# Two graph layers and a router: the first twelve destination tiles are normalised among the products of the other thirteen

## The diff under test

The second half of each layer gets work for destination tiles 13 to 24, whose sums the first half has completed. After `take_half(0)` VectorE makes their variances, ScalarE takes the Sqrt after the fourth widening of the second half, and VectorE makes their factors. Then a loop of five turns of four source tiles goes on with widenings and column sums as before, and in each turn handles one pair of the twelve tiles: VectorE normalises the two tiles and applies g and beta after the first of the four (`affine`), ScalarE applies Silu after the third (`silu`), and in layer 1 VectorE adds the pair to X and takes statistics at the fourth (`add_to_x`). The sixth pair is done after the loop.

The tail handles tiles 0 to 12 only, in chunks of 5, 4 and 4. `Logits` gets a list that maps a position in its order to a tile: layer 1 turns tiles 13 to 24 first, without a wait for X, and ScalarE's copies of them are put between the normalisations and Silus of the tail; then follow tiles 0 to 12. The experts' blocks, the loads and TensorE's products are not edited.

```diff
-    def __init__(self, k, stack, layer, chunks_):
+    def __init__(self, k, stack, layer, chunks_, tiles):
...
+        def turn(p):
+            n = self.tiles[p]
             for c, part in self.chunks:
                 if n == part.start:
                     pe.wait_ge(x_ready, c + 1)
-            wait_if(pe, self.tT_ready, n - 1)
+            wait_if(pe, self.tT_ready, p - 1)
...
     def scalar(self, act, part):
         for n in range(part.start, part.stop):
+            p = self.tiles.index(n)
+            act.wait_ge(self.turned, p + 1)
...
+    FIRST, EARLY = HALVES[0]
+    AHEAD, TURNS = 4, (NT - 5) // 4
+    PAIRS = EARLY // 2
...
-                with act.Fori(0, NT // 4) as i:
+                def silu(p):
+                    act.wait_ge(shifted, p + 1)
+                    act.activation(R[:, pair(p), :], R[:, pair(p), :], ACT.Silu).then_inc(silu_done, 1)
+
+                for g in range(NT, NT + AHEAD):
+                    widen(g, g % RING, g % 2, 64 * (g // RING + 1))
+                act.wait_ge(var_ready, 1)
+                act.activation(small[:, 4, :], k["VAR"][:, FIRST:FIRST + EARLY], ACT.Sqrt,
+                               bias=k["EPSC"][:, 0:1]).then_inc(std_ready, 1)
+                with act.Fori(0, TURNS) as i:
                     for c in range(4):
-                        g = NT + 4 * i + c
-                        widen(g, (NT + c) % RING, (NT + c) % 2, 64 * (i + (NT + c) // RING + 1))
+                        g = NT + AHEAD + c
+                        widen(g + 4 * i, g % RING, g % 2, 64 * (i + g // RING + 1))
+                        if c == 2:
+                            silu(i)
                 widen(2 * NT - 1, (2 * NT - 1) % RING, (2 * NT - 1) % 2, 64 * ((2 * NT - 1) // RING + 1))
+                for p in range(TURNS, PAIRS):
+                    silu(p)
...
+                def affine(p):
+                    for r in range(2):
+                        tile = R[:, at(FIRST + 2 * p + r), :]
+                        normalise(dve, k, tile, tile, FIRST + 2 * p + r).then_inc(normed, 1)
+                    dve.wait_ge(normed, 2 * p + 2)
+                    wide_rows = [P, 2, D]
+                    dve.tensor_tensor(R[:, pair(p), :], R[:, pair(p), :], brows[:, 1:2, :].to_broadcast(wide_rows),
+                                      ALU.mult).then_inc(scaled, 1)
+                    dve.wait_ge(scaled, p + 1)
+                    dve.tensor_tensor(R[:, pair(p), :], R[:, pair(p), :], brows[:, 2:3, :].to_broadcast(wide_rows),
+                                      ALU.add).then_inc(shifted, 1)
+
+                def add_to_x(p):
+                    dve.wait_ge(silu_done, p + 1)
+                    dve.tensor_tensor(X[:, pair(p), :], X[:, pair(p), :], R[:, pair(p), :], ALU.add).then_inc(x_ready, 1)
+                    dve.wait_ge(x_ready, p + 1)
+                    for r in range(2):
+                        dve.bn_stats(ST[:, at(FIRST + 2 * p + r), :], X[:, at(FIRST + 2 * p + r), :])
+
+                dve.wait_ge(spread, EARLY)
+                early_variance()
+                dve.wait_ge(w_in, 32)
+                for g in range(NT, NT + AHEAD):
+                    add_up(g, 1, g % 2)
+                early_factors()
+                with dve.Fori(0, TURNS) as i:
+                    for c in range(4):
+                        if c == 3 and layer == 1:
+                            add_to_x(i)
+                        g = NT + AHEAD + c
+                        add_up(g + 4 * i, 1, g % 2)
+                        if c == 0:
+                            affine(i)
...
-            chunks_ = [(c, slice(5 * c, 5 * c + 5)) for c in range(NT // 5)]
+            late = HALVES[1][1]
+            chunks_ = [(c, slice(lo, hi)) for c, (lo, hi) in enumerate(((0, 5), (5, 9), (9, late)))]
+            order = list(range(late, NT)) + list(range(late))
...
+                normed_chunk(chunks_[0][1])
+                turned_early(0, 2)
+                normed_chunk(chunks_[1][1])
+                turned_early(2, 4)
+                silu_chunk(*chunks_[0])
+                normed_chunk(chunks_[2][1])
+                turned_early(4, 8)
+                silu_chunk(*chunks_[1])
+                turned_early(8, EARLY)
+                silu_chunk(*chunks_[2])
                 if layer == 1:
-                    logits.scalar(act, chunks_[-1][1])
+                    for _, part in chunks_:
+                        logits.scalar(act, part)
                     logits.finish(act)
```

More of the change, by code:

```diff
@@ L1320 @@
 class Logits:
-    def __init__(self, k, stack, layer, chunks_):
+    def __init__(self, k, stack, layer, chunks_, tiles):
         nc = k["nc"]
-        self.k, self.layer, self.chunks = k, layer, chunks_
+        self.k, self.layer, self.chunks, self.tiles = k, layer, chunks_, tiles
         tag = f"logits{layer}_"
@@ L1396, in ffn @@
         chunks_ = [(c, slice(lo, hi)) for c, (lo, hi) in enumerate(((0, 6), (6, 12), (12, 17), (17, 22), (22, NT)))]
-        logits = Logits(k, s, 0, chunks_)
+        logits = Logits(k, s, 0, chunks_, list(range(NT)))
         block = s.enter_context(nc.Block())
@@ L2024, in gnn_layer, with pair @@
             cleared, biased = sem("sums_cleared"), sem("bias_added")
+            small = sb("ln_small", [P, 5, EARLY])
+            var_ready, std_ready = sem("early_var"), sem("early_std")
+            normed, scaled, shifted = sem("early_normed"), sem("early_scaled"), sem("early_shifted")
+            silu_done, x_ready, spread = sem("early_silu"), sem("early_x"), sem("spread")
             block = s.enter_context(nc.Block())
+            def pair(p, n=2):
+                return at(FIRST + 2 * p, n)
             def slot_of(h, j):
@@ L2129, in spread_of @@
                         dve.wait_ge(r_ready, h * HALVES[0][1] + j + 1)
-                        dve.bn_stats(ST[:, lo + j, :], R[:, lo + j, :])
+                        dve.bn_stats(ST[:, lo + j, :], R[:, lo + j, :]).then_inc(spread, 1)
                     dve.wait_ge(biased, NT)
@@ L2157, in _, with early_variance @@
                 take_half(0)
[L2158 to L2162, removed]
+                def early_variance():
+                    st = ST[:, FIRST:FIRST + EARLY, :]
+                    msum, diff, m2, sq = (small[:, j, :] for j in range(4))
+                    link(dve.tensor_tensor(msum, st[:, :, 1], st[:, :, 4], ALU.add))
+                    link(dve.tensor_tensor(diff, st[:, :, 1], st[:, :, 4], ALU.subtract))
+                    link(dve.tensor_tensor(m2, st[:, :, 2], st[:, :, 5], ALU.add))
+                    link(dve.tensor_tensor(sq, diff, diff, ALU.mult))
+                    link(dve.tensor_scalar(m2, m2, 1.0 / D, None, ALU.mult))
+                    dve.scalar_tensor_tensor(out=k["VAR"][:, FIRST:FIRST + EARLY], in0=sq, scalar=0.25, in1=m2,
+                                             op0=ALU.mult, op1=ALU.add).then_inc(var_ready, 1)
@@ new lines, in _ @@
+                for g in range(NT, NT + AHEAD):
[9 more added lines that the diff above has]
+                            affine(i)
+                for p in range(TURNS, PAIRS):
+                    affine(p)
@@ L2163, in _ @@
+                add_up(2 * NT - 1, 1, 1)
+                if layer == 1:
+                    for p in range(TURNS, PAIRS):
+                        add_to_x(p)
                 take_half(1)
@@ L2281, in normed_chunk, with turned_early, silu_chunk @@
                     ins.then_inc(normed, 1)
[L2283 to L2286, removed]
+                def turned_early(lo, hi):
+                    if layer == 1:
+                        logits.scalar(act, slice(late + lo, late + hi))
+                def silu_chunk(c, part):
                     act.wait_ge(shifted, c + 1)
                     act.activation(R[:, part, :], R[:, part, :], ACT.Silu).then_inc(silu_done, 1)
-                    if layer == 1 and c:
-                        logits.scalar(act, chunks_[c - 1][1])
+                normed_chunk(chunks_[0][1])
[8 more added lines that the diff above has]
+                silu_chunk(*chunks_[2])
                 if layer == 1:
-                    logits.scalar(act, chunks_[-1][1])
+                    for _, part in chunks_:
+                        logits.scalar(act, part)
                     logits.finish(act)
```

29 lines of the change are left out of this document (17 added, 12 removed).

## What the kernel has to compute

```python
def _gnn_layer(x, row, col, W, b, g, beta):
    agg = jax.ops.segment_sum(x[col], row, num_segments=n)
    deg = jnp.maximum(jax.ops.segment_sum(ones, row, num_segments=n), 1.0)[:, None]
    h = (x + agg / deg) @ W.T + b
    mu = jnp.mean(h, axis=-1, keepdims=True)
    var = jnp.mean(jnp.square(h - mu), axis=-1, keepdims=True)
    return jax.nn.silu((h - mu) * jax.lax.rsqrt(var + EPS) * g + beta)
...
x = x + _L1_gnn_ref(_layernorm(x, axis=-1), ...)          # two such layers
x = x + _L1_ffn_ref(_layernorm(x, axis=-1)[None], ...)    # router: logits = xt @ Wr + br, then experts
```

## Where the time went without the edit

| | us |
|---|---|
| median of 3 runs | 2809.07 (2808.21 to 2824.49) |
| profiled run | 2811.28 |
| its span, first to last instruction | 2809.5 |
| mean granted TensorE clock of the span | 0.923 of 2.4 GHz |
| layer 0: products of both halves, about | 1594 to 1907 |
| layer 0: tail | 1919.6 to 1941.4 |
| layer 1: products of both halves, about | 1941.6 to 2249.6 |
| layer 1: tail with router | 2262.0 to 2307.5 |

### Its profile

One profiled execution on the slowest core, in us unless ns is written; L12 is line 12 of the kernel. 1 busy time (PEld: TensorE's weight loads), 2 busy tenths in 40 slices (PEclk: granted clock), 3 DMA queues, 4 the chain that ended last, 5 costly groups with the idle time before them and its releaser, 6 DMA issues. The chain is left out here.

```text
span 2809.5 us, 49979 instructions
## 1 busy us (share of the span) xinstructions
PE 2291.3 (82%) x10903; PEld 1803.6 (64%) x10904; DVE 1475.0 (53%) x2939; ACT 1228.3 (44%) x2503; POOL 720.7 (26%) x720
## 2 busy tenths in 40 slices
PE   2788876888888885997378399994999944999995
PEld 1344443666666663886367288883888843888885
DVE  7799975889898986334623644434001064111113
ACT  1799933777777771223233132223222241222221
POOL 0000012777777760002273311000110005102013
PEclk9899997999999998998589699996999956999998
DMA  5412222777777760000266322211222104656555
GB/s 199 195 74 76 76 83 89 208 213 212 213 212 213 212 183 36 1 0 4 85 200 185 107 67 69 71 55 54 71 67 73 49 2 173 218 192 220 191 206 178
DMA packets 183896, 353.27 MB, mean 126 GB/s; under 512 B 55347, under 2 KB 138728, under 8 KB 179112
## 3 DMA queue, kind: packets, MB, share of 16 engines
q1 hardware_dynamic: 138328, 206.94, 22.6%
q0 software_dynamic: 45520, 145.80, 18.2%
HBM read 275.32 MB, written 77.31 MB: 126 GB/s over the span
## 5 line engine op out<-in xcount | busy, mean ns | idle before, releaser
L2200 PE MATMUL gnn_p<-gnn_y,gnn_counts_wide 128*128 (+1 forms) x2500 | 553.0, 381 | 2.7 <-DVE R_kept L2135 2.5
L2200 PEld LDWEIGHTS gnn_p<-gnn_y,gnn_counts_wide 128*128 128x128 f32 x2500 | 472.5, 191 | 69.1 <-DVE R_kept L2135 6.8
L856 POOL DMA_INDIRECT kv_pair<-kv,gather_idx x448 | 427.9, 955 | 150.4 <-issue 101.2
L2071 ACT CAST gnn_counts_wide<-gnn_counts 128x1664 f32<-128x1664 uint16 x100 | 157.9, 1579 | 421.4 <-PE gnn_p L2200 403.7
L956 PE MATMUL p_edge_q<-QX_kept,onehot_turned 128*128 x904 | 264.2, 415 | 62.1 <-ACT onehot_turned L919 55.7
L1923 ACT ACTIVATE experts_hidden<-experts_p_hidden,experts_pack 128x256 f32<-128x256 f32 x290 | 134.3, 473 | 341.5 <-PE experts_p_hidden L1955 341.5
L1955 PE MATMUL experts_p_hidden<-experts_turned,experts_pack 128*128 128x256 f32 x1160 | 264.1, 383 | 2.1 <-DVE experts_turned L1854 1.2
L956 PEld LDWEIGHTS p_edge_q<-QX_kept,onehot_turned 128*128 128x128 f32 x904 | 155.2, 191 | 167.1 <-issue 151.6
L1964 PE MATMUL experts_p_y<-experts_pack,experts_hidden 128*128 128x256 f32 x1160 | 260.9, 380 | 0.0
L1955 PEld LDWEIGHTS experts_p_hidden<-experts_turned,experts_pack 128*128 128x128 f32 x1160 | 223.0, 192 | 33.7 <-issue 2.8
L564 PE MATMUL adj_p<-adj_onehot_src,adj_onehot_key 128*128 128x416 f16 x1200 | 234.4, 346 | 6.8 <-DVE adj_onehot_src L538 4.6
(11 more groups left out here) (358 smaller groups left out, 3183.3 us busy)
## 6 DMA issues: line engine op xcount, KB each, us to landing
experts_pack<-experts SPq DMA_DIRECT2D x29, 2052.0 KB, 8.7
gnn_counts<-adj SPq DMA_DIRECT2D x400, 104.0 KB, 2.2
adj<-adj_counts SPq DMA_DIRECT2D x100, 208.0 KB, 1.9
experts_rows<-slots_in SPq DMA_DIRECT2D x60, 256.0 KB, 3.6
slots_out<-experts_y SPq DMA_DIRECT2D x58, 256.0 KB, 7.7
experts_rest<-experts SPq DMA_DIRECT2D x60, 130.0 KB, 7.4
kv_pair<-kv,gather_idx POOLq DMA_INDIRECT x448, 3.8
slots_in<-R_kept SPq DMA_DIRECT2D x2, 3328.0 KB, 14.0
```

The lines of the kernel that those rows point to most:

```text
L856: pool.indirect_dma_start(kv[r][:, j, :], None, a["kv"], bass.IndirectOffsetOnAxis(ap=idx[r][:, j:j + 1], axis=0)).then_inc(kv_in[r], 16)
L2071: act.copy(wide[b][:], raw[r][:].rearrange("p q s -> p (q s)")).then_inc(wide_ready, 1)
L2200: mm = pe.matmul(bank[:, off:off + D], wide[b][:, j * P:(j + 1) * P], y[:, at(n), :].squeeze(1), start=first and off == 0, stop=last and ( ...
```

## A guess before measuring

TensorE bounds each layer's second half, so only the tails can shorten: 8.8 + 7.5 = 16.3 us off the profiled 2811.28 gives 2795.0, against the median 2792.8, so 2793; range 2786 to 2803.

## On the chip

Faster: a run takes 0.61% less time than it did.

| | median us | runs | ratio to before, 95% interval |
|---|---|---|---|
| before | 2808.95 | 4 | |
| changed | 2793.78 (2789.74 to 2794.00) | 4 | 0.9939 (0.9918 to 0.9960) |

Forecast 2793.0, range 2786 to 2803. The change brought 15.2 us of the forecast 16.3. That is six thousandths of the whole: by the interval it is clear of no change, though it stays under the one per cent that the prediction counted as the same.

A forecast was written before the change was run, and what follows sets the result against it.

The forecast's parts named there:

- First tail: First graph layer, after its products: 13 tiles instead of 25, last Silu ending at 12.7 instead of 21.64 us, gain 8.9.
- The extra Sqrt load: Ahead of the first layer's tail: Sqrt needs a table load of 1.28 us, making it 0.15 later; net gain 8.8.
- Second tail: Second graph layer, first normalisation to the logits' copy: 37.7 us instead of 45.14, gain 7.5 (bounds 1.7 to 10.3).
- ScalarE's new wait: Second layer's tail: four normalisations stand behind the first copy of a turned tile, a new wait of 2.6 us.
- Work inside the products: Second halves of both layers: the early tiles' work on ScalarE and VectorE costs nothing, covered by ScalarE's 4.03 us idle.
- the number of table switches: ScalarE, whole change: four more switches than before, three in idle time and one costing 0.15 us.
- the slower rival: Second halves, 12 Silu steps: ScalarE becomes the bound, TensorE stalling once Silu and load exceed 4.03 us; chance 0.03.
- The tightest place: Start of the first layer's second half: early statistics delay the column sums, leaving 1.1 us of room; cost 0, at most 1.
- ScalarE's order in the router: Rival, second layer's tail: ScalarE's order eats the router's gain, 1.7 us instead of 7.5, total 2798.6; chance 0.08.
- The upper clock: Rival, second layer's tail: the router runs at the upper clock, 14 us more gained, total 2779; chance 0.02.
- a fixed moment: Rival, behind the tails: something waits for a fixed moment, so the change moves nothing, total 2809; chance 0.04.

The follow-up runs named there:

- again: The changed kernel run once more without an edit: 2791.26 us, ratio 0.9948 to before.
- layer1_only: The changed kernel with the first graph layer put back to the function of before, so only the second is changed: 2798.24 us, ratio 0.9972.
- fill3: The changed kernel with three unread ScalarE copies of 1664 columns behind each Silu in the loop of both layers: 2790.76 us, ratio 0.9944.
- fill6: The changed kernel with six unread ScalarE copies of 1664 columns behind each Silu in the loop of both layers: 2847.35 us, ratio 1.0132.
- late_sums: The changed kernel with two unread VectorE additions between early variance and first column sums of each layer's second half: 2798.61 us in a single run.
- interleaved_busy: The changed kernel with router weights and Silu table loaded earlier, one normalisation behind each copy, and unread products keeping TensorE busy up to layer 1's tail: 2783.55 us.

## Looking back

### Why the prediction was right, and where it was not

**First tail: right.** Forecast 12.7 us from the first normalisation to the end of the last Silu, measured 12.69. The extra Sqrt load is there (1914.93, 1.28). Net 8.8 forecast, the stretch of layer 0 lost 8.1 to 8.9 in the pairs above.

**Second tail: right in size, with one term that varies.** Forecast 37.7, measured 37.40 and 37.41 where the weights landed in 3.2 us. From the first copy to the last the forecast had 31.05 (5.15 to 36.2), and the changed kernel and `again` both took 31.11. The forecast had taken the landing of before for fixed; it runs from 1.84 to 3.65 us over these traces, and 35.99 was the luck of one execution. ScalarE's new wait was there (0.81 us before the first copy in the changed kernel, 2.23 in `layer1_only`, 2.6 forecast) and was cheap, as said: where nothing interrupted, the copies went on at 1.17, and the logits' copy 1.50 behind the last.

**Work inside the products: free, as forecast.** Pitch 5.61, no wait of TensorE for a widening. The affine operations took 0.69 (forecast 0.68), Silu 0.63 (0.7).

**Wrong: the number of table switches.** Four more were forecast, 22 came: 38 loads against 16 in the whole program. In the loop the program loads a table before each Silu, and another before the first widening of each turn, though a widening is only a conversion, and the one right behind Silu (1795.32) runs without a load. The prediction had allowed for the first, not for the second. It cost nothing, because the second lies in another step of 4.03 idle (idle time left: 2.09 and 2.73). The Trainium skill ("ScalarE: Activation LUTs", section What ACT_TABLE_LOAD costs) gives 1283 ns for the load itself, and the trace agrees: 1283 in the mean. Of the drain that the prediction quoted from it, these loads show nothing: the load at 1791.30 starts 0.02 after the widening's end, and Silu 0.02 after the load's.

**Wrong: the threshold of the slower rival.** "TensorE stalls once Silu and load exceed 4.03" left out that the widened tile itself lies ready for another 4.03. The room for one long step is about 8, as `fill3` (6.54, no wait) and `fill6` (11.37, a wait of 3.49) show. And the price beyond it was too low: a stalled step costs its wait and, in the mean, some 2 us of lower clock, 5.6 instead of 3.5. There are also ten such steps and not twelve, since behind each layer's last Silu comes no widening. The rival was thus further off than the prediction had it, and worse once reached.

**The tightest place: right.** 1.1 forecast, 1.00 read, about 0.8 by `late_sums`.

**The rivals.** ScalarE's order in the router: with what ScalarE does between the copies added whole the tail would have been 43.5, and it was 35.99 and 37.40 in the changed kernel's two traces. Even the old order of tiles, with all 13 normalisations before the first copy, kept 5.6 of 7.7 us; a gain of 1.7 was too low a bound. The upper clock: the router ran at 0.50 in the changed kernel too (last line of the busy times in the section on the result), and `interleaved_busy` shows that even a router started at the upper clock drops out of it. The Trainium skill's rule that sustained activity releases the clock ("TensorE: Matmul & The Clock Gate", Part 1) is not borne out for this work: TensorE is busy 4.00 of 4.00 us from 2264 to 2268, as the profile counts it, at 0.50. Nothing waited for a fixed moment behind the tails: from the next load after them to the end the program took 498.2 and 498.3 us before, 497.5 in both traces after.

### What to carry to other kernels

In a stage that one engine bounds, the neighbours' idle time is room for the next stage's work; with two buffers the room for one long step was about twice the idle time of a step, but beyond it a stall cost the wait and, mostly, a slower TensorE after it. Before costing a tail, look for what in it waits for a load that could have been issued long before: here that and the order of ScalarE's instructions brought some 5 us more than the change as made. Compare single profiles stretch by stretch, since a stretch that nobody edited differed by 6 us between two executions of one kernel.

### What was not expected of the hardware

- A wait of TensorE of 3.49 us among full products put the granted clock to 0.50 for the next 5.5 us, and it was 0.96 in the 4 us after these; behind another wait of the same length it stayed at 1.00.
- The router's work stayed at a clock of 0.50 with TensorE busy 4.00 of 4.00 us by the profile, even when it had begun at 1.00.
- A load of the router's weights took from 1.84 to 3.65 us to land, nine times in ten over 3.
- In a loop, a table is loaded on ScalarE before a plain conversion (L2084), 10 times here, at 1.28 us each.
